# A two-layer decoder: routing and weight planes made inside the first chunk of each expert phase

## The chip, the cores and the metric

The kernel runs on one core of a Trainium2 chip. A time is the device time of one execution in microseconds (us). The kernel before took 1923.11 us (median of three runs, 1921.07 to 1924.34). In the text PE is TensorE, DVE is VectorE, ACT is ScalarE, POOL is GpSimd, and SP is SyncE, which issues all the large DMAs here.

## The reference

A decoder of two layers works on x of 32 sequences with 56 tokens and 128 features, in fp32. Each layer has a token mixer, a cross attention to a context of 1500 rows, and a mixture of experts, each followed by a residual and a layernorm:

```python
x = ln(x + attention0(x)); x = ln(x + cross0(ctx, x)); x = ln(x + experts0(x))
x = ln(x + state_space1(x)); x = ln(x + cross1(x, ctx)); x = ln(x + experts1(x))
# experts0: 8 experts, 512 hidden, top 2 of 8 logits
top, idx = top_k(x @ w_router.T, 2); w = softmax(top)
h = gelu(w_up[e] @ x + b_up[e]); y = sum_k w[k] * (w_down[idx[k]] @ h + b_down[idx[k]])
# experts1: 8 experts and a shared one, 256 hidden, sigmoid scores divided by their sum
y = shared(x) + sum_e w[e] * (silu(x @ gate_w[e]) * (x @ up_w[e])) @ down_w[e]
# cross1: 16 heads of 64; q.k of a head is xn @ (w_q[h] @ w_k[h].T) @ ctx.T
```

All experts are computed for all tokens, and the two chosen ones get their weight, the others zero.

## The kernel before, in words

The program is a row of phases, each a block of its own on all engines with its own semaphores; `run` goes to the next when every engine is through. They are setup, self attention, the first cross attention (`context_attention_phase`, names `ca_`, to 331.7 us), routing and experts of layer 0 (names `route_` and `moe_`, to 557 us), state space, the second cross attention (names `xa_`, to 1743 us), and routing and experts of layer 1. A **pair** is two sequences; the 16 pairs are taken in four **chunks** of four pairs (448 tokens) in the expert phases.

A product of the experts is three matmuls of fp32r operands: high by high, low by high, high by low, where high is the operand rounded by a copy and low is what is left (`split_product`, L1370 to L1372). So each weight has two planes, `up_hi` and `up_lo` and so on, and each activation too (`moe_x_lo` L1452, `moe_hid_lo` L1463).

`routing_phase` makes four things before the experts begin. DVE finds the two best of 8 logits for each token of all 16 pairs (L1121 to L1126), the weights (L1129 to L1140), and spreads them over the experts by one-hot products of 128x128 (L1141 to L1145). PE turns the table (L1163), it is stored to DRAM (L1080), and the expert phase reads it back spread over all partitions (`moe_spread`, L1335). ACT makes all the high planes (L1193), POOL the low planes of `up` (layer 0) or `gate` (layer 1) (L1097), DVE the other low planes (L1155). In layer 0 four 512 KB weights are loaded (L1074) and multiplied head by head to `key_query` and `value_out`, the **fold products** for the second cross attention (PE L1178, ACT L1201). In layer 1 SP loads the expert weights (L1078).

`expert_phase` runs over chunks and experts. PE makes the hidden tiles of expert e and then projects those of e-1. In layer 0 ACT computes gelu twice, once to fp32 and once rounded (L1610, L1614); in layer 1 silu, and DVE multiplies (L1511). DVE makes the low half of each tile, and `weigh` multiplies the projection by its weight out of PSUM (L1536, L1539). POOL adds the parts (L1310) and, for the chunk before, makes the rstd of the layernorm of the tail (L273, L278, L309, L314). In layer 0's first chunk DVE also finds a bound of `key_query` (L1472) and scales from it (L1481 to L1491), and POOL scales and splits `key_query` (`split_key_query`, L1287 to L1291) in four parts at e = 4 to 7. Each engine runs its list in order, and the order is what the code writes.

## Time and profile before

| what | value |
|---|---|
| median of three runs | 1923.11 us |
| the profiled execution, and its span | 1922.08 us, 1920.4 us |
| busy: PE, DVE, ACT, POOL | 1676.0, 1582.6, 1266.6, 923.8 us |
| routing of layer 0, from the first DVE operation to the first expert matmul | 333.30 to 354.98 us |
| routing of layer 1, the same | 1744.17 to 1764.58 us |
| experts of layer 0, of layer 1 | to 557 us, to 1920 us |
| the second cross attention | 633.7 to 1743 us |

The shares of the whole span are an average over unlike phases. The second cross attention is more than half of it, and the change touches only the loads at its start; so what counts is read from the stretches that the change touches: the end of the first cross attention, the two routings, the first chunks and the last chunk of layer 0.

### The profile page before, as it was taken

Reading aid. Unit: us, or ns where it says so; the run is one execution under the profiler, and the core shown is the slowest. Engines: PE = TensorE matmul, PEld = TensorE weight load, DVE = VectorE, ACT = ScalarE, POOL = GpSimd, SP = SyncE. Lnnn points to the kernel's source line nnn. Section 1 sums busy time; section 2 is a strip of 40 time slices with the busy share of each in tenths; the row PEclk is TensorE's granted clock in tenths of the full one; section 3 lists DMA queues with packets and bytes.
Section 4 is the critical chain, followed back from the end, with each engine's and each line's share of the span. In section 5 each row is a group of like instructions: output and inputs, shape, how many; then the busy total and the mean of one; then the engine's idle time right before and its main releaser. Section 6 shows DMA issues by size and latency. Waiting matters only on the chain. (4 is left out here: it accounts for less than half of the span.)

```text
span 1920.4 us, 34799 instructions
## 1 busy us (share of the span) xinstructions
PE 1676.0 (87%) x10393; PEld 1019.1 (53%) x10393; DVE 1582.6 (82%) x2949; ACT 1266.6 (66%) x2096; POOL 923.8 (48%) x721
## 2 busy tenths in 40 slices
PE   4887996889957589999999999999999999994997
PEld 2554665777732245445544544554554455453886
DVE  4985785877757699999999999999999999985887
ACT  2441332877722688878887887888788788864553
POOL 4640111363322774656657565565656657421333
PEclk9987998799977699999999999999999999997998
DMA  5202884211100399888898988988898898983231
GB/s 194 85 0 83 327 332 179 86 39 48 39 33 0 85 194 197 182 179 195 180 192 183 191 185 176 200 180 188 182 192 187 173 205 175 180 153 118 46 77 31
DMA packets 632267, 281.86 MB, mean 147 GB/s; under 512 B 601852, under 2 KB 606236, under 8 KB 631452
## 3 DMA queue, kind: packets, MB, share of 16 engines
q1 hardware_dynamic: 632204, 281.10, 63.1%
q8 instruction: 30, 0.49, 0.1%
q14 instruction: 33, 0.27, 0.0%
HBM read 129.02 MB, written 1.05 MB: 68 GB/s over the span
## 5 line engine op out<-in xcount | busy, mean ns | idle before, releaser
L2345 DVE SCALAR_TENSOR_TENSOR xa_h<-xa_psum,xa_rinv,xa_h 128x500 f16<-128x500 f32 x672 | 452.7, 729 | 0.9 <-ACT xa_h L2464 0.7
L2464 ACT ACTIVATE xa_h<-xa_psum,xa_rinv 128x1000 f16<-128x1000 f32 x448 | 370.6, 880 | 51.4 <-DVE xa_rinv L2336 51.1
L2448 ACT ACTIVATE xa_psum<-xa_psum,xa_bias,unscale_s 128x1500 f32<-128x1500 f32 x224 | 352.4, 1573 | 7.5
L2201 PE MATMUL xa_psum<-xa_c_hi,xa_q_hi 128*128 128x500 f16 x672 | 258.0, 384 | 56.5 <-DVE xa_h L2345 54.0
L2325 DVE TENSOR_REDUCE xa_psum<-xa_psum 128x1 f32<-128x1000 f32 x224 | 269.3, 1202 | 11.6 <-PE xa_psum L2203 11.5
L2226 PE MATMUL xa_psum<-xa_prT,xa_n_hi 128*128 128x512 f16 (+1 forms) x768 | 271.0, 353 | 3.4 <-issue 1.6
L2227 PE MATMUL xa_psum<-xa_prT,xa_n_hi 128*128 128x512 f16 (+1 forms) x768 | 270.9, 353 | 0.0
L2228 PE MATMUL xa_psum<-xa_prT,xa_n_lo 128*128 128x512 f16 (+1 forms) x768 | 270.8, 353 | 0.0
L2202 PE MATMUL xa_psum<-xa_c_lo,xa_q_hi 128*128 128x500 f16 x672 | 253.3, 377 | 0.0
L2203 PE MATMUL xa_psum<-xa_c_hi,xa_q_lo 128*128 128x500 f16 x672 | 253.1, 377 | 0.0
L2108 POOL TENSOR_SCALAR xa_ctxT<-xa_ctxT,scales 128x1500 f32<-128x1500 f32 x31 | 128.0, 4128 | 174.4 <-DMA xa_ctxT<-in_ctxT 174.0
L2329 DVE TENSOR_REDUCE xa_negmax<-xa_psum 128x1 f32<-128x512 f32 x224 | 154.9, 692 | 25.9
L2201 PEld LDWEIGHTS xa_psum<-xa_c_hi,xa_q_hi 128*128 128x128 f16 x672 | 65.0, 97 | 202.5 <-DVE xa_h L2345 183.4
L1463 DVE TENSOR_TENSOR moe_hid_lo<-moe_hid,moe_hid_hi 128x448 fp32r<-128x448 f32 x200 | 129.9, 675 | 34.0 <-ACT moe_hid_hi L1614 28.4
L2445 ACT ACTIVATE xa_bias<-xa_negmax,unscale_s 128x1 f32<-128x1 f32 x224 | 66.3, 296 | 132.1 <-DVE xa_negmax L2329 125.7
L2129 POOL TENSOR_SCALAR xa_ctxP<-xa_ctxP,scales 128x1536 f32<-128x1536 f32 x32 | 133.0, 4158 | 19.4 <-DMA xa_ctxP<-in_ctxP 19.4
L2226 PEld LDWEIGHTS xa_psum<-xa_prT,xa_n_hi 128*128 128x128 f16 x768 | 76.1, 99 | 91.6 <-issue 16.7
L1310 POOL TENSOR_TENSOR moe_acc<-moe_acc,moe_part 128x448 f32<-128x448 f32 x52 | 64.2, 1235 | 105.0 <-DVE moe_part L1539 53.7
L2228 PEld LDWEIGHTS xa_psum<-xa_prT,xa_n_lo 128*128 128x128 f16 x768 | 75.0, 98 | 70.2
L1610 ACT ACTIVATE moe_hid<-moe_psum,up_bias 128x448 f32<-128x448 f32 x128 | 84.0, 656 | 39.0 <-PE moe_psum L1372 34.4
L2227 PEld LDWEIGHTS xa_psum<-xa_prT,xa_n_hi 128*128 128x128 f16 x768 | 75.0, 98 | 65.2
L2203 PEld LDWEIGHTS xa_psum<-xa_c_hi,xa_q_lo 128*128 128x128 f16 x672 | 65.9, 98 | 77.7 <-issue 2.1
(327 smaller groups left out, 3669.6 us busy)
## 6 DMA issues: line engine op xcount, KB each, us to landing
ctxN<-in_ctxP SPq DMA_DIRECT2D x16, 1536.0 KB, 9.4
xa_ctxP<-in_ctxP SPq DMA_DIRECT2D x32, 768.0 KB, 4.3
ctxT<-in_ctxT SPq DMA_DIRECT2D x16, 1500.0 KB, 6.3
xa_ctxT<-in_ctxT SPq DMA_DIRECT2D x32, 750.0 KB, 4.8
moe_spread<-weight_rows SPq DMA_DIRECT2D x16, 1024.0 KB, 8.4
xa_prT<-xa_h SPq DMA_TRANSPOSE x192, 5.5
up<-in_F_up SPq DMA_DIRECT2D x1, 2048.0 KB, 7.9
down<-in_F_down SPq DMA_DIRECT2D x1, 2048.0 KB, 12.0
```

What stands on the lines that cost most here:

```text
L2129: pool.tensor_scalar(ctxP[:, :], ctxP[:, :], k.scales[:, 0:1], None, ALU.mult).then_inc(n_scaled, 1)
L2201: nc.tensor.matmul(out, qh, c_hi[:, b, a:z], start=True, stop=False)
L2202: nc.tensor.matmul(out, qh, c_lo[:, b, a:z], start=False, stop=False)
L2203: done = nc.tensor.matmul(out, ql, c_hi[:, b, a:z], start=False, stop=True)
L2226: nc.tensor.matmul(out, nh, ph, start=(kt == 0), stop=False)
L2227: nc.tensor.matmul(out, nh, pl, start=False, stop=False)
L2228: done = nc.tensor.matmul(out, nl, ph, start=False, stop=(kt == KT - 1))
L2325: nc.vector.tensor_reduce(psum[:, bank + 1, W:W + 1], psum[:, bank:bank + 2, 0:W], AX.XY, ALU.max)\
L2329: nc.vector.tensor_reduce(negmax[:, s % 2, :], flat_psum[:, top:top + 512], AX.X, ALU.max, negate=True)\
L2345: nc.vector.scalar_tensor_tensor(low, psum[:, bank + a:bank + z, 0:W], rinv[:, s % 2, :], high, ALU.mult, ALU.subtract).then_inc(h2_ready, 1)
L2448: nc.scalar.activation(psum[:, bank:bank + 3, 0:W], psum[:, bank:bank + 3, 0:W], ACT.Exp, bias=bias[:, s % 2, :], scale=k.unscale_s[:, :], ...
L2464: nc.scalar.activation(h[:, H_SLOT[s], 0, a * W:z * W].rearrange("p (a c) -> p a c", c=W), psum[:, bank + a:bank + z, 0:W], ACT.Identity, ...
```

## The change

`routing_phase` is gone, with its block and its clearing of semaphores, in both layers. Its work stands elsewhere:

- **Routing.** It is done on DVE inside the first chunk, four pairs at a time (`route(c)`), the first part ahead of the first hidden tiles, the others between experts. PE turns each part's 128x32 table between two experts and waits for it there. Each part is stored apart, the table in DRAM is ordered by chunk, so that `moe_spread` reads 8 KB in a row for each partition and half. In the first chunk `weigh` of an expert comes one expert later.
- **Planes.** In layer 0 DVE makes the high planes by copies of 128x512, in layer 1 ACT makes them (128x256), two experts ahead. POOL makes all low planes, four experts' before its loop and then three experts ahead of the add.
- **Fold products.** They are in the last three steps of the first cross attention; their weights are loaded during self attention.
- **Others.** `split_key_query` stands in the last chunk of layer 0 (e = 1 to 4), ahead of the tail's rstd. The bound and the scales stand at e = 4 and 5 of the first chunk. SP issues the expert weights of layer 1 at the start of the second cross attention.

```diff
+            def fold(g):
+
+                pe.wait_ge(exp_ready, this(PAIRS // PER - 1, PER, PER))
+                if g >= 4:
+                    pe.wait_ge(fold_kept, g - 3)
+                a, b = k.fold_weights[0:2] if g < FOLDS // 2 else k.fold_weights[2:4]
+                for j in range(4):
+                    h = 4 * (g % (FOLDS // 2)) + j
+                    rows, h = slice(h // 8 * DH1, (h // 8 + 1) * DH1), h % 8
+                    done = nc.tensor.matmul(psum[:, g % 4, j * D:(j + 1) * D], a[rows, h, :], b[rows, h, :],
+                                            start=True, stop=True)
+                done.then_inc(fold_ready, 1)
...
+            def low_plane(e):
+
+                for name, (source, hi, lo) in k.parts.items():
+                    pool.wait_ge(high_kept[name], e + 1)
+                    pool.tensor_tensor(flat(lo[:, e]), flat(source[:, e]), flat(hi[:, e]).bitcast(fp32), ALU.subtract)\
+                        .then_inc(low_kept[name], 1)
...
+                if first:
+                    for e in range(AHEAD + 1):
+                        low_plane(e)
                 for e in range(1, NE):
-                    if first and layer == 0 and e >= E - 4:
-                        split_key_query(e - (E - 4))
+                    if first and e + AHEAD < NE:
+                        low_plane(e + AHEAD)
+                    if end and layer == 0 and e <= 4:
+                        split_key_query(e - 1)
                     if e == 1:
...
+            store_weights(0)
+            sp.wait_ge(rows_stored, 16)
             for half in range(2):
                 load(0, half)
+            for c in range(1, CHUNKS):
+                store_weights(c)
+            sp.wait_ge(rows_stored, CHUNKS * 16)
...
+            def turn_weights(c):
+
+                pe.wait_ge(weights_ready, c + 1)
+                pe.wait_ge(turned_kept, c)
+                if layer == 0 and c == CHUNKS - 1:
+                    pe.wait_ge(top_ready, 1)
+                nc.tensor.transpose(psum[0:CK * E, 7, 384:512], k.expert_weights[:, c, :, :].rearrange("p e g -> p (e g)"),
+                                    k.ident[:, :]).then_inc(turned_ready, 1)
...
+            def between(e):
+
+                if e % 2 == 0 and e // 2 < CHUNKS:
+                    turn_weights(e // 2)
+                if layer == 0 and e == 5:
+                    pe.wait_ge(tops_ready, 1)
+                    pe.wait_ge(turned_kept, 3)
+                    for v in range(3):
+                        done = nc.tensor.transpose(psum[:, 7, v * 128:(v + 1) * 128],
+                                                   k.tops[:, v:v + 1].to_broadcast([128, 128]), k.ident[:, :])
+                    done.then_inc(tops_spread, 1)
...
+            def route(c):
+
+                pairs = range(c * CK, (c + 1) * CK)
+                g = slice(c * CK, (c + 1) * CK)
+                if layer == 1:
+                    find_best(pairs)
+                for p in pairs:
+                    done = nc.vector.max_index(index_u[:, p, :], best[:, p, :], scores[:, p, :])
+                step(done)
+                step(nc.vector.tensor_copy(index[:, g, :], index_u[:, g, 0:2]))
+                if layer == 0:
+                    w1 = inv
+                    if c == 0:
+                        dve.wait_ge(exp_ready, 1)
+                        step(nc.vector.tensor_scalar(total[:, :, :], e2[:, :, :], 1.0, None, ALU.add))
+                        step(nc.vector.reciprocal(inv[:, :, :], total[:, :, :]))
+                        step(nc.vector.tensor_tensor(w2[:, :, :], e2[:, :, :], inv[:, :, :], ALU.mult))
+                else:
+                    w1 = gap
+                    step(nc.vector.tensor_tensor(total[:, g, :], best[:, g, 1:2], best[:, g, 0:1], ALU.add))
+                    step(nc.vector.reciprocal(inv[:, g, :], total[:, g, :]))
+                    nc.vector.tensor_tensor(gap[:, g, :], best[:, g, 0:1], inv[:, g, :], ALU.mult).then_inc(route_done, 1)
+                    nonlocal routed
+                    routed += 1
+                    step(nc.vector.tensor_tensor(w2[:, g, :], best[:, g, 1:2], inv[:, g, :], ALU.mult))
+                for x, w in enumerate((w1, w2)):
+                    step(nc.vector.tensor_tensor(hot[:, x, :, :], k.expert_index[:, :].unsqueeze(1).to_broadcast([128, CK, E]),
+                                                 index[:, g, x:x + 1].to_broadcast([128, CK, E]), ALU.is_equal))
+                    step(nc.vector.tensor_tensor(products[:, x, :, :], hot[:, x, :, :],
+                                                 w[:, g, :].to_broadcast([128, CK, E]), ALU.mult))
+                nc.vector.tensor_tensor(k.expert_weights[:, c, :, :].rearrange("p e g -> p g e"), products[:, 0, :, :],
+                                        products[:, 1, :, :], ALU.add).then_inc(weights_ready, 1)
+
+            def keep_weights(c):
+
+                dve.wait_ge(turned_ready, c + 1)
+                nc.vector.tensor_copy(weights_T[:, c, :], psum[0:CK * E, 7, 384:512]).then_inc(turned_kept, 1)
+
+            def high_planes(e):
+
+                for name in k.parts:
+                    high(dve, nc.vector.tensor_copy, name, e)
+
+            def prepare(e):
...
             if layer == 0:
-                bound()
+                high(dve, nc.vector.tensor_copy, "up", 0)
+                x_low(0)
+                find_best(range(PAIRS))
+                nc.vector.tensor_tensor(gap[:, :, :], best[:, :, 1:2], best[:, :, 0:1], ALU.subtract).then_inc(gap_ready, 1)
+                high(dve, nc.vector.tensor_copy, "down", 0)
+                high_planes(1)
+            else:
+                nc.vector.tensor_tensor(biased[:, :, :], k.logits[:, :, :],
+                                        k.router_bias_row1[:, :].unsqueeze(1).to_broadcast([128, PAIRS, E]),
+                                        ALU.add).then_inc(biased_ready, 1)
+                x_low(0)
+                dve.wait_ge(exp_ready, 1)
+            route(0)
 
             def chunk(i, tail, first=False, end=False):
...
                 def hidden(e):
 
+                    if first and layer == 0 and e + 2 < NE:
+                        high_planes(e + 2)
...
-                    if first and layer == 0 and e == 2:
-                        find_scales()
-                    weigh(e - 1)
+                    if first:
+                        prepare(e)
+                        if e >= 2:
+                            weigh(e - 2)
+                    else:
+                        weigh(e - 1)
                 if not end:
                     x_low(i + 1)
+                if first:
+                    weigh(NE - 2)
                 weigh(NE - 1)
...
+
+            if layer == 0:
+                x_high(0)
+                act.wait_ge(gap_ready, 1)
+                nc.scalar.activation(e2[:, :, :], gap[:, :, :], ACT.Exp).then_inc(exp_ready, 1)
+            else:
+                high(act, copy, "gate", 0)
+                high(act, copy, "up", 0)
+                x_high(0)
+                act.wait_ge(biased_ready, 1)
+                nc.scalar.activation(scores[:, :, :], biased[:, :, :], ACT.Sigmoid).then_inc(exp_ready, 1)
+                high(act, copy, "down", 0)
+                high_planes(1)
 
...
+            for name, loads in k.expert_loads.items():
+                for array, dst in loads:
+                    sp.dma_start(dst, k.dram[array]).then_inc(k.expert_loaded[name], 16)
```

On DVE at the start of layer 0's experts, before, the one-hot products (`route_hot` and the next four) and the low planes of `down` precede everything of the first chunk:

```order
L1141 TENSOR_TENSOR route_hot<-expert_index,route_index 128x128
L1142 TENSOR_TENSOR route_biased<-route_hot,route_inv 128x128
L1143 TENSOR_TENSOR route_hot<-expert_index,route_index 128x128
L1144 TENSOR_TENSOR route_first<-route_hot,route_w 128x128
L1145 TENSOR_TENSOR expert_weights<-route_biased,route_first 128x16x8
L1155 TENSOR_TENSOR down_lo<-down,down_hi 128x512 x8
L1031 UNCONDITIONAL_BRANCH
L1440 UNCONDITIONAL_BRANCH
L1452 TENSOR_TENSOR moe_x_lo<-x_feat,moe_x_hi 128x448
L1468 TENSOR_REDUCE moe_bounds<-gamma 128x1
L1470 TENSOR_REDUCE moe_bounds<-beta 128x1
L1472 TENSOR_REDUCE tops<-key_query 128x1
```

On the same engine after the change, from the first part's weights on (`moe_products` are the one-hot products of four pairs, L1148 the high planes, L1468 the turned table's copy):

```order
L1460 TENSOR_TENSOR moe_products<-moe_hot,moe_w 128x32
L1462 TENSOR_TENSOR expert_weights<-moe_products 128x4x8
L1148 CAST up_hi<-up 128x512
L1148 CAST down_hi<-down 128x512
L1386 TENSOR_TENSOR moe_hid_lo<-moe_hid,moe_hid_hi 128x448 x4
L1468 COPY moe_weights_T<-moe_psum 32x128
L1148 CAST up_hi<-up 128x512
L1148 CAST down_hi<-down 128x512
L1386 TENSOR_TENSOR moe_hid_lo<-moe_hid,moe_hid_hi 128x448 x4
L1439 MAX_INDEX moe_index_u<-moe_best,logits 128x8 x4
L1441 CAST moe_index<-moe_index_u 128x8
L1458 TENSOR_TENSOR moe_hot<-expert_index,moe_index 128x32
```

The one row of low planes has left DVE, two high planes stand ahead of each expert's four subtractions, and small routing operations stand between the experts.

On POOL in layer 0's first chunk, before, from the first three adds (`moe_acc`) on:

```order
L1310 TENSOR_TENSOR moe_acc<-moe_acc,moe_part 128x448 x3
L1287 TENSOR_SCALAR key_query<-key_query,scales 128x512
L1289 CAST kq_hi<-key_query 128x512
L1291 TENSOR_TENSOR kq_lo<-key_query,kq_hi 128x512
L1310 TENSOR_TENSOR moe_acc<-moe_acc,moe_part 128x448
```

And after the change, from the second add on:

```order
L1197 TENSOR_TENSOR moe_acc<-moe_acc,moe_part 128x448
L1172 TENSOR_TENSOR up_lo<-up,up_hi 128x512
L1172 TENSOR_TENSOR down_lo<-down,down_hi 128x512
L1197 TENSOR_TENSOR moe_acc<-moe_acc,moe_part 128x448
L1172 TENSOR_TENSOR up_lo<-up,up_hi 128x512
L1172 TENSOR_TENSOR down_lo<-down,down_hi 128x512
L1197 TENSOR_TENSOR moe_acc<-moe_acc,moe_part 128x448 x3
L1197 TENSOR_TENSOR moe_mixed<-moe_acc,moe_part 128x8x56
```

The splits have gone. Ten low planes stand ahead of the first add, and two more ahead of each of the next three.

On POOL in the last chunk of layer 0, before (L273 and L278 are the tail's rstd, L309 and L314 that of the inner layernorm, L329 the store of a tail):

```order
L1310 TENSOR_TENSOR moe_acc<-moe_acc,moe_part 128x448
L273 TENSOR_TENSOR moe_var_eps<-moe_mean_var,eps 128x1
L278 TENSOR_TENSOR moe_rstd<-moe_var_eps,minus_half 128x1
L309 TENSOR_TENSOR moe_var_eps<-moe_mean_var,eps 128x1
L314 TENSOR_TENSOR moe_rstd<-moe_var_eps,minus_half 128x1
L329 COPY x_tok<-moe_xn 128x128
L1310 TENSOR_TENSOR moe_acc<-moe_acc,moe_part 128x448
```

And after the change, the same step:

```order
L1197 TENSOR_TENSOR moe_acc<-moe_acc,moe_part 128x448
L1162 TENSOR_SCALAR key_query<-key_query,scales 128x512
L1164 CAST kq_hi<-key_query 128x512
L1166 TENSOR_TENSOR kq_lo<-key_query,kq_hi 128x512
L273 TENSOR_TENSOR moe_var_eps<-moe_mean_var,eps 128x1
L278 TENSOR_TENSOR moe_rstd<-moe_var_eps,minus_half 128x1
L309 TENSOR_TENSOR moe_var_eps<-moe_mean_var,eps 128x1
L314 TENSOR_TENSOR moe_rstd<-moe_var_eps,minus_half 128x1
L329 COPY x_tok<-moe_xn 128x128
L1197 TENSOR_TENSOR moe_acc<-moe_acc,moe_part 128x448
```

The scaling, the cast and the subtraction of a quarter of `key_query` stand between the add and the rstd.

## Rows read from the trace of the kernel before

**Rows 1.** Busy time in two stretches: window, length, engines (instructions), PE clock, DMA, GB/s.

```profile
355.00:398.00 43.00, 42.90 (x203) 38.81 (x204) 33.65 (x50) 35.90 (x68) 19.44 (x14) 0.97 0.30 73
1764.60:1800.00 35.40, 34.94 (x163) 31.58 (x164) 26.80 (x46) 20.28 (x38) 7.75 (x7) 0.96 0.47 88
```

**Rows 2.** Timeline, routing of layer 0: start us, us, engine, line, operation, count, [idle before].

```profile
333.30 1.19 DVE L1121 MAX8 route_best<-logits 128x8 f32<-128x8 f32 x16 [1.55 <-PEq L73]
...
338.08 11.03 POOL L1097 TENSOR_TENSOR up_lo<-up,up_hi 128x512 fp32r<-128x512 f32 x8 [8.07 <-ACT up_hi L1193]
338.22 1.27 DVE L1141 TENSOR_TENSOR route_hot<-expert_index,route_index 128x128 f32<-128x128 f32 x1
...
354.98 0.74 PE L1370 MATMUL moe_psum<-moe_x_hi,up_hi 128*128 128x448 f32 x1 [3.13 <-DVE moe_x_lo L1452]
```

**Rows 3.** Groups by line and form, DVE, 346 to 348 and 354.5 to 398 us.

```profile
L1155 DVE TENSOR_TENSOR down_lo<-down,down_hi 128x512 fp32r<-128x512 f32 x3 | 5.1, 1751 | 0.0
...
L1463 DVE TENSOR_TENSOR moe_hid_lo<-moe_hid,moe_hid_hi 128x448 fp32r<-128x448 f32 x32 | 24.7, 793 | 8.2 <-ACT moe_hid_hi L1614 8.1
```

**Rows 4.** Timeline, DVE, clean subtractions and the nearest one-input operation (group, 558 to 632).

```profile
512.99 2.22 DVE L1463 TENSOR_TENSOR moe_hid_lo<-moe_hid,moe_hid_hi 128x448 fp32r<-128x448 f32 x4
...
L1851 DVE TENSOR_SCALAR ss_keep<-ss_decay 32x448 f32<-32x448 f32 x4 | 1.5, 381 | 3.8 <-ACT ss_decay L1899 3.8
```

**Rows 5.** Groups by line and form, POOL, 354.5 to 410 us.

```profile
L1287 POOL TENSOR_SCALAR key_query<-key_query,scales 128x512 f32<-128x512 f32 x4 | 9.6, 2390 | 0.0
L1310 POOL TENSOR_TENSOR moe_acc<-moe_acc,moe_part 128x448 f32<-128x448 f32 x6 | 8.0, 1326 | 23.8 <-DVE moe_part L1536 23.8
L1291 POOL TENSOR_TENSOR kq_lo<-key_query,kq_hi 128x512 f16<-128x512 f32 x4 | 5.4, 1338 | 0.3
L1289 POOL CAST kq_hi<-key_query 128x512 f16<-128x512 f32 x4 | 3.2, 792 | 0.3
```

**Rows 6.** Timeline, low half of x in later chunks, and PE's wait in chunk 1.

```profile
395.68 0.61 DVE L1452 TENSOR_TENSOR moe_x_lo<-x_feat,moe_x_hi 128x448 fp32r<-128x448 f32 x1
...
406.14 0.47 PE L1426 MATMUL moe_psum<-ident,moe_mixed 128*128 128x128 f32 x1 [3.48 <-POOL moe_mixed L1310]
...
445.94 0.62 DVE L1452 TENSOR_TENSOR moe_x_lo<-x_feat,moe_x_hi 128x448 fp32r<-128x448 f32 x1
...
492.66 0.61 DVE L1452 TENSOR_TENSOR moe_x_lo<-x_feat,moe_x_hi 128x448 fp32r<-128x448 f32 x1
...
1799.02 0.62 DVE L1452 TENSOR_TENSOR moe_x_lo<-x_feat,moe_x_hi 128x448 fp32r<-128x448 f32 x1
```

**Rows 7.** Timeline, DVE and POOL, the last chunk of layer 0.

```profile
523.14 0.35 DVE L295 TENSOR_SCALAR moe_xn<-moe_r,moe_mean_var,moe_rstd 128x128 f32<-128x128 f32 x1 [0.30 <-POOL moe_rstd L278]
...
517.97 1.15 POOL L1310 TENSOR_TENSOR moe_acc<-moe_acc,moe_part 128x448 f32<-128x448 f32 x1
522.29 0.19 POOL L273 TENSOR_TENSOR moe_var_eps<-moe_mean_var,eps 128x1 f32<-128x1 f32 x1 [3.17 <-DVE moe_mean_var L268]
```

**Rows 8.** Timeline, PE, the end of the first cross attention, and the folds.

```profile
324.54 0.45 PE L852 MATMUL ca_psum<-ident,ca_o_tok 128*128 128x128 f32 x1 [1.71 <-DVE logits L362]
329.70 0.46 PE L335 MATMUL ca_psum<-ident,ca_xn 128*128 128x128 f32 x1 [1.42 <-DVE logits L362]
...
338.67 5.87 PE L1178 MATMUL route_psum<-route_wkT,route_wqT 64*128 64x128 f32 x29 [7.22 <-DMA route_wkT<-in_L_wkT]
```

**Rows 9.** Timeline, layer 1: routing to the first matmul.

```profile
1744.17 0.29 DVE L1114 TENSOR_TENSOR route_biased<-logits,router_bias_row 128x128 f32<-128x128 f32 x1 [1.04 <-PEq L73]
1752.03 0.69 DVE L1142 TENSOR_TENSOR route_biased<-route_hot,route_gap 128x128 f32<-128x128 f32 x1
...
1749.76 6.44 POOL L1097 TENSOR_TENSOR gate_lo<-gate,gate_hi 128x256 fp32r<-128x256 f32 x9 [7.73 <-ACT gate_hi L1193]
...
1764.58 0.74 PE L1370 MATMUL moe_psum<-moe_x_hi,gate_hi 128*128 128x448 f32 x1 [9.04 <-DVE moe_x_lo L1452]
```

**Rows 10.** DMA issues, 350 to 372 us: KB each, median us to landing.

```profile
moe_spread<-weight_rows SPq DMA_DIRECT2D x2, 1024.0 KB, 11.4
```

More of the change, by code:

```diff
@@ L1205, in expert_phase, with step_and_folds @@
+            def step_and_folds(i, s):
+                step(i, s)
+                for g in FOLD_AT.get(drain(i, s), ()):
+                    keep_fold(g)
+            steps.run(act, step_and_folds)
 def expert_phase(k, layer):
@@ L1541, in chunk @@
                 hidden(0)
+                if first:
+                    prepare(0)
                 for e in range(1, NE):
@@ L1602, in chunk @@
                 for e in range(NE):
+                    if first and layer == 1 and e + 2 < NE:
+                        high_planes(e + 2)
                     for j in range(HT):
```

266 lines of the change are left out of this document (89 added, 177 removed).

## The prediction

> **What bounds the kernel now.** I read the slices of the span first: more than half of it is the second cross attention, which the change touches only by loads at its start. So I went to the stretches that change, and read each by its timeline, then the groups by line for prices, then busy time by window for what has slack. In layer 0 the routing runs from 333.30 us to the first expert matmul at 354.98, 21.7 us in which no expert matmul is done [rows 2]; in layer 1 from 1744.17 to 1764.58, 20.4 us [rows 9]. Behind them the first chunks are bound by PE: in layer 0 it is busy for 42.90 of 43.00 us, DVE for 33.65 and POOL for 19.44; in layer 1 PE for 34.94 of 35.40, DVE for 26.80 [rows 1]. DVE there waits 8.1 us for ACT's rounded tiles [rows 3]. The reader is to see a long stretch without matmuls, and next to it one in which DVE has some 9 us free and POOL more. The change moves the first into the second. The question is whether what is moved fits.
>
> **First chunk of layer 0.** I count on DVE, from its first routing operation at 333.30 to the end of its last weighting of the chunk. Before, the low half of the next x starts at 395.68 [rows 6] and one weighting of about 0.7 us follows, so the end is 397.0, or 63.7 us.
> After, DVE's list holds all it had in the chunk, 33.65 us [rows 1]. Of that, 32 subtractions took 793 ns each; where POOL is quiet four take 2.22 us, 555 ns each [rows 3, 4]. So 32 x 0.238 = 7.6 us of it is contention with POOL, and 26.0 is work.
> Routing joins. It took from 333.30 to the end of five products of 1.27 us begun at 338.22, so 11.3 us [rows 2]; a product of the same size without POOL beside it takes 0.29 [rows 9], so 11.3 - 5 x 0.98 = 6.4 us clean. Cut in four, six small operations become 24; 18 more at an estimated 0.2 us are 3.6, and four copies of the turned table 1.2: 11.2 us.
> The 16 high planes join. No such copy is in the trace on DVE. From below, the nearest row is a one-input operation on 448 columns, 0.381 us [rows 4]; from above, the clean subtraction scaled to 512 columns, 0.63. That is 6.1 to 10.1 us; I take 8.0, the middle. So DVE has 45.2 us of work.
> Then contention. POOL now makes 16 low planes at 1.41 us (11.03 for 8) [rows 2] and seven adds at 1.33 [rows 5], 31.9 us in all. The low price is that of the old first chunk: 7.6 us lost in 19.44 us of POOL, so 12.5. The high price is from the densest row: a subtraction beside a plane takes 1.75 us and not 0.63, so 1.12 us lost for each POOL operation [rows 3, 4], 23 x 1.12 = 25.8. I take 18, nearer the low price by a little, since some 10 us of DVE's list are weightings out of PSUM and searches, which no row shows to be slowed. With about 1 us of waits the sum is 45.2 + 18 + 1 = 64.2 us against 63.7: **+0.5**, from -7 (low contention and cheap copies) to +8.
> Put otherwise: PE starts its first matmul some 19 us earlier, and gives nearly all of it back by waiting for DVE's subtractions and for the low planes. What would be late next is the weight table: `moe_spread` lands 11.4 us after its issue [rows 10], and the first weighting is due about as soon as it can be there; I leave that in the range.
>
> **Chunk 1 of layer 0.** Before, chunk 1 lasts from 395.68 to 445.94, chunk 2 to 492.66: 50.3 and 46.7 us [rows 6]. The difference is the wait of PE for the last add, 3.48 us at 406.14 [rows 6], which stood behind the last split of `key_query`. The splits leave this place: **-3.4**, bounds -4.5 and -2.
>
> **Last chunk of layer 0.** A quarter of `key_query` costs POOL 2.39 + 0.79 + 1.34 = 4.5 us [rows 5], and stands ahead of the tail's rstd, for which DVE waits in each step already (0.30) [rows 7]; behind DVE's normalization wait its subtractions, and PE for those. POOL was idle for 3.17 us ahead of the rstd [rows 7], so it comes 1.3 us late in each of three steps (the first split has its place before the loop's tail). Of 4 us some is caught up in the tail: **+3.0**, bounds +1 and +5.
>
> **End of the first cross attention.** 29 fold matmuls took 5.87 us, 0.20 each, once their weights had landed [rows 8]. Twelve go into a wait of 1.71 us, 2.4 - 1.7 = +0.7; of the next 20, 12 go ahead of a transpose that waited 1.42 us, +1.0; the last eight wait for ACT's copies out of the same four banks and stand ahead of the last logits, +1.2 by estimate. **+2.9**, bounds +1.5 and +4.5.
>
> **First chunk of layer 1.** DVE had 26.80 us [rows 1]; routing clean and in four parts is 12 by the same reckoning; no copies, since ACT makes these planes. Beside planes of 0.72 us (6.44 for 9) a product took 0.69 and not 0.29 [rows 9], so 0.40 lost for each of 27 planes at most, 10.8. With 1.5 us for the sigmoid ahead, 51.1 us. Before, from 1744.17 to the end of the low x at 1799.02 and a weighting: 56.1. PE has 34.94 us of matmuls after a first wait of some 11 us for the first part's table, and the two bounds don't lie on each other; I give 2.5 us for that: **-2.5**, bounds -9 (no contention) and +4 (each plane its whole 0.72).
>
> **Loads.** The fold weights and the weights of layer 1 are issued where nothing waits for them soon: 0.
>
> Sum: 0.5 - 3.4 + 3.0 + 2.9 - 2.5 = +0.5 on the profiled execution's 1922.08, which is 1 us under the median of 1923.11. I predict **1923 us**, its own range 1919 to 1928.
>
> **Rivals.**
> A. *The ports are cheap.* DVE loses to POOL only what it lost in the old first chunk or less, and the copies run at the price of the one-input row; PE stays the bound behind a short start. For it: DVE's free time in both chunks [rows 1], and small operations that need little of SBUF. Against it: products slowed from 0.29 to 1.27 us by one POOL stream [rows 2, 9]. It gives -7 in layer 0, -9 in layer 1, and with the other terms 1922 - 16 + 2.5 = 1908; half of it is 1915.
> B. *DVE is blocked for each POOL operation.* One mechanism: a two-input operation on DVE and one on POOL don't overlap, so each plane and add costs DVE 1.12 us in layer 0 and 0.72 in layer 1. It decides from the point where DVE has no waits left to absorb it, about the second expert. It gives +8 and +4, the rstd in the last chunk its full +5, and 1922 + 8 - 3.4 + 5 + 2.9 + 4 = 1938; by three quarters of it, 1934. For it: the three subtractions of 1.75 us [rows 3]; against it: in the old chunk POOL's 19.44 us cost 7.6, not 19.
> The Trainium skill (SBUF — State Buffer, section "SBUF: two separate sides") says that DVE and GpSimd share a port pair by an exclusive lock for a whole instruction, taken by a GpSimd operation and by a DVE one with two SBUF inputs or in a two-port mode. The slowed subtractions agree with it, and the 7.6 us don't contradict it, as DVE was waiting anyway for part of POOL's time; by that rule the copies would be blocked too, which would speak for rival B.
> C. *A load is late.* The weight table of the first part reaches the first weighting too late, or 3.5 MB for layer 1 at the second cross attention's start hold up its first transposes. It would be some +6: 1928.
>
> **How the numbers follow.** Within 0.2% (3.8 us) is what a measurement of this kernel can tell from no change. Forecast 0.38, A (all between 1905 and 1918) 0.37, B 0.16, C 0.09. The forecast's own range gives 0.32 within, 0.02 faster and 0.04 slower; A 0.34 faster and 0.03 within; B slower; C 0.07 slower and 0.02 within. Faster 0.36, same 0.37, slower 0.27. The range reaches to A's end and B's three quarters: 1907 to 1934.
>
> **What would show it.** In the new profile: the first matmul about 3 us after the end of the first cross attention; DVE without idle time in both first chunks, its subtractions at 0.9 to 1.1 us on average; copies between 0.38 and 0.63; chunk 1 as long as chunk 2; DVE's waits for the rstd in the last chunk over 1 us in three steps; about 3 us more in the cross attention's end. The prediction is wrong if DVE has waits in the first chunk and PE has none (A), or if its subtractions there average over 1.2 us (B).

## The result, and the profile after

The changed kernel takes 1929.67 us (median of ten runs, 1926.58 to 1932.63), the kernel before 1922.76 (ten runs on the same chip). The ratio is 1.0035, 95% interval 1.0026 to 1.0045: **slower by about 7 us**. I had forecast 1923 us and no change. The wide range, 1907 to 1934, held the time; my own, 1919 to 1928, did not, and the slowdown was not forecast. The profiled execution took 1930.23 us, its span 1928.5, which is 8.1 us over the span before.

The timeline of DVE gives marks that both kernels have: the last reduction of the first cross attention, the first operation of the experts' phase, the low half of x in each chunk, the last logits. Those of the changed kernel:

```profile
336.97 0.18 DVE L991 TENSOR_REDUCE tops<-ca_tops 128x1 f32<-128x32 f32 x1
339.65 0.43 DVE L1148 CAST up_hi<-up 128x512 fp32r<-128x512 f32 x1 [2.50 <-PEq L73]
...
401.41 0.61 DVE L1375 TENSOR_TENSOR moe_x_lo<-x_feat,moe_x_hi 128x448 fp32r<-128x448 f32 x1
...
449.45 0.61 DVE L1375 TENSOR_TENSOR moe_x_lo<-x_feat,moe_x_hi 128x448 fp32r<-128x448 f32 x1
...
496.21 0.61 DVE L1375 TENSOR_TENSOR moe_x_lo<-x_feat,moe_x_hi 128x448 fp32r<-128x448 f32 x1
...
1747.24 0.17 DVE L362 COPY logits<-xa_psum 128x8 f32<-128x8 f32 x1 [1.60 <-PE xa_psum L358]
...
1806.42 0.62 DVE L1375 TENSOR_TENSOR moe_x_lo<-x_feat,moe_x_hi 128x448 fp32r<-128x448 f32 x1
```

Two marks of the kernel before that [rows 2, 6] don't have, the next-to-next-to-last logits on PE and the last logits on DVE:

```profile
322.47 0.36 PE L358 MATMUL ca_psum<-router,ca_xnT 128*128 128x8 f32 x2 [0.49 <-issue]
...
1742.96 0.17 DVE L362 COPY logits<-xa_psum 128x8 f32<-128x8 f32 x1 [1.39 <-PE xa_psum L358]
```

The last chunk ends where SP issues the next phase's first load (557.83 and 564.20 us), the state space where PE starts the second cross attention (635.35 and 641.95). All from one profile of each kernel, stage by stage in us:

| stage | before | after | difference | forecast |
|---|---|---|---|---|
| up to the next-to-next-to-last logits of the first cross attention | 322.47 | 321.49 | -1.0 | 0 |
| from there to the experts' first operation on DVE (layer 0) | 10.8 | 18.2 | **+7.3** | +2.9 |
| first chunk of layer 0, to the low x of chunk 1 | 62.4 | 61.8 | -0.6 | +0.5 |
| chunk 1 | 50.3 | 48.0 | -2.2 | -3.4 |
| chunk 2 | 46.7 | 46.8 | 0 | 0 |
| last chunk, to the next phase | 65.2 | 68.0 | +2.8 | +3.0 |
| state space | 77.5 | 77.8 | +0.2 | 0 |
| second cross attention, to its last logits | 1107.6 | 1105.3 | -2.3 | 0 |
| from there to the low x of layer 1's chunk 1 | 56.1 | 59.2 | **+3.1** | -2.5 |
| the rest | | | +0.7 | 0 |

The rows add up to the 8.1, but for rounding. Two of them carry the miss: the end of the first cross attention and the first chunk of layer 1. The terms that I had worked out most closely, layer 0's chunks, came out.

**The end of the first cross attention.** PE's timeline there, to be set against [rows 8]:

```profile
321.49 0.36 PE L358 MATMUL ca_psum<-router,ca_xnT 128*128 128x8 f32 x2 [0.49 <-issue]
321.78 2.60 PE L823 MATMUL ca_psum<-wkT,wqT 64*128 64x128 f32 x24
...
332.14 0.47 PE L335 MATMUL ca_psum<-ident,ca_xn 128*128 128x128 f32 x1
332.55 3.78 PE L823 MATMUL ca_psum<-wo,wvT 64*128 64x128 f32 x16
336.26 0.59 PE L358 MATMUL ca_psum<-router,ca_xnT 128*128 128x8 f32 x2
```

L823 are the folds. Before, PE stood idle between its short steps; now 24 records fill the first gap in 2.60 us, 0.108 each at a granted clock of 1.00 (2.4 GHz), and the next 40 run at about 0.2 us each, at a clock of 0.50 (1.2 GHz), from 327.4 to 336.3 without a gap but for the last transpose (L335), ahead of the last logits (L358). The whole is 64 records and not 32. Some 1.0 of the 7.3 us lies behind all this: DVE waits 2.50 us for the new phase, where it waited 1.55 [rows 2].

**Layer 0's first chunk.** Busy time by window (window, length, then PE, PEld, DVE, ACT, POOL with their counts, PE clock, DMA share, GB/s), the first row layer 0, the second layer 1:

```profile
339.60:401.00 61.40, 46.61 (x187) 39.24 (x187) 58.53 (x145) 36.61 (x67) 30.98 (x21) 0.86 0.13 49
1747.00:1806.00 59.00, 43.56 (x161) 36.71 (x161) 41.07 (x138) 31.16 (x68) 27.35 (x33) 0.78 0.15 55
```

In layer 0 DVE is busy for 58.5 of 61.4 us, where PE was the bound before [rows 1]. The groups of DVE there show what it pays:

```profile
L1386 DVE TENSOR_TENSOR moe_hid_lo<-moe_hid,moe_hid_hi 128x448 fp32r<-128x448 f32 x32 | 31.0, 1016 | 1.7 <-ACT moe_hid_hi L1648 1.6
L1148 DVE CAST down_hi<-down 128x512 fp32r<-128x512 f32 x8 | 6.3, 790 | 0.0
...
L1148 DVE CAST up_hi<-up 128x512 fp32r<-128x512 f32 x8 | 3.3, 416 | 2.5 <-PEq L73 2.5
```

A subtraction takes 1016 ns on average and not 793 [rows 3]; `up_hi`, made where POOL still waits for it, 416 ns, `down_hi`, made beside POOL's `up_lo`, 790.

**Layer 1's first chunk.** In the second row above neither PE nor DVE is full, and PE's mean granted clock is 0.78, where it was 0.96 before [rows 1]. POOL's timeline shows why PE has gaps:

```profile
1764.10 0.72 POOL L1172 TENSOR_TENSOR down_lo<-down,down_hi 128x256 fp32r<-128x256 f32 x1
1777.65 1.16 POOL L1197 TENSOR_TENSOR moe_acc<-moe_acc,moe_part 128x448 f32<-128x448 f32 x1 [12.84 <-DVE moe_part L1544]
1778.76 1.20 POOL L1172 TENSOR_TENSOR gate_lo<-gate,gate_hi 128x256 fp32r<-128x256 f32 x1
1779.92 1.10 POOL L1172 TENSOR_TENSOR up_lo<-up,up_hi 128x256 fp32r<-128x256 f32 x1
...
1791.53 1.16 POOL L1197 TENSOR_TENSOR moe_acc<-moe_acc,moe_part 128x448 f32<-128x448 f32 x1 [6.66 <-DVE moe_part L1544]
1792.64 1.19 POOL L1172 TENSOR_TENSOR gate_lo<-gate,gate_hi 128x256 fp32r<-128x256 f32 x1
```

POOL has made the planes of five experts by 1764.8, then waits 12.84 us for the part that it is to add, and only then makes the planes of the sixth; the same again at 1791.53 for the eighth. PE's timeline:

```profile
1766.52 0.28 PE L1327 MATMUL moe_psum<-ident,expert_weights 128*32 128x128 f32 x1 [2.19 <-DVE expert_weights L1462]
...
1777.11 0.28 PE L1327 MATMUL moe_psum<-ident,expert_weights 128*32 128x128 f32 x1 [1.41 <-DVE expert_weights L1462]
...
1781.12 0.71 PE L1268 MATMUL moe_psum<-moe_x_hi,gate_hi 128*128 128x448 f32 x1 [2.00 <-issue]
...
1794.99 0.71 PE L1268 MATMUL moe_psum<-moe_x_hi,gate_hi 128*128 128x448 f32 x1 [1.99 <-issue]
```

PE waits for the turned weights (L1327) and twice 2.0 us (1781.12, 1794.99). The profile names no releaser for these two, but each ends within 0.1 us of POOL's `up_lo` of that expert (1779.92 and 1.10, 1793.80 and 1.10). The matmul behind the wait takes 0.71 us where others behind a wait take 0.44, and the granted clock from 1781 to 1785 is 0.50, the lower of the two levels.

### The profile page after: what moved, and what is told of

Its sections match the earlier page's. It is cut to its first block and busy times, and to the rows that moved or that the text cites. A ratio compares the mean times of both kernels' runs of the same rounds, so it can differ in the third digit from the quotient of the medians.

```text
span 1928.5 us, 34847 instructions
## 1 busy us (share of the span) xinstructions
PE 1685.7 (87%) x10399; PEld 1024.7 (53%) x10399; DVE 1591.2 (83%) x2994; ACT 1258.9 (65%) x2079; POOL 951.8 (49%) x747
## 3 DMA queue, kind: packets, MB, share of 16 engines
HBM read 129.02 MB, written 1.05 MB: 67 GB/s over the span
## 5 line engine op out<-in xcount | busy, mean ns | idle before, releaser
L2358 DVE TENSOR_REDUCE xa_psum<-xa_psum 128x1 f32<-128x1000 f32 x224 | 269.3, 1202 | 11.0 <-PE xa_psum L2236 10.8
L2362 DVE TENSOR_REDUCE xa_negmax<-xa_psum 128x1 f32<-128x512 f32 x224 | 154.9, 691 | 25.8
L1386 DVE TENSOR_TENSOR moe_hid_lo<-moe_hid,moe_hid_hi 128x448 fp32r<-128x448 f32 x200 | 137.6, 722 | 23.8 <-ACT moe_hid_hi L1648 18.1
L2260 PEld LDWEIGHTS xa_psum<-xa_prT,xa_n_hi 128*128 128x128 f16 x768 | 75.0, 98 | 65.2
```

What stands on the lines that cost most here:

```text
L1386: nc.vector.tensor_tensor(hid_lo[:, e % 2, j, :], hid[:, u % HR, :], hid_hi[:, e % 2, j, :].bitcast(fp32), ALU.subtract).then_inc(lo_ready, 1)
L2260: nc.tensor.matmul(out, nh, pl, start=False, stop=False)
L2358: nc.vector.tensor_reduce(psum[:, bank + 1, W:W + 1], psum[:, bank:bank + 2, 0:W], AX.XY, ALU.max)\
L2362: nc.vector.tensor_reduce(negmax[:, s % 2, :], flat_psum[:, top:top + 512], AX.X, ALU.max, negate=True)\
```

## Experiments

Stages were read from each profile by the marks above, so edits in different phases could share a kernel. How far a stage moves of itself: layer 0's first chunk took 61.8, 61.8, 61.5 and 60.2 us in four kernels with the same code there, and 53.3 and 55.9 in two others that share theirs; layer 1's took 59.2, 59.2, 59.1 and 57.2 in four, and 51.0, 52.8 and 51.9 in three others. Under 2.5 us in layer 0 and 2 us in layer 1 is therefore no finding. Even the start of the first cross attention's end moved from 318.4 to 323.9 us among the changed kernels.

**Folds left out.**

```diff
-        FOLD_AT = {3: (0, 1, 2), 4: (3, 4, 5), 5: (6, 7)}
+        FOLD_AT = {3: (), 4: (), 5: ()}
...
+            pool.memset(k.key_query[:, :, :], 0.01)   # and value_out, at the phase's start
```

> The changed kernel without the fold products in the first cross attention: key_query and value_out are filled by POOL with a constant at that phase's start, so the products are left out. Theory (the folds are 64 matmul records, not 32, and PE runs through them in the phase's last 10 us): the expert phase of layer 0 starts on DVE at 332.3 to 333 us and not 339.65, all later stages keep their length, about -7 us against the changed kernel, 1923 us. Rival (the end is late because ACT's copies and the longer wait for the phase's end cost, or because the fold weights' loads slow the phases before): the start moves by less than 3 us.

Measured: from the next-to-next-to-last logits to the experts' first operation 11.0 us, not 18.2 (before: 10.8); ratio to before 1.0015 (1.0004 to 1.0026), 1924.31 us. The folds cost 7.1 us there, the theory's 7; without them the phase's end and its waits together cost what they did before. The experts began at 330.1, earlier than expected, because the cross attention's end started 2.4 us earlier in this run, within what that start moves of itself. The whole kernel shows less than the stage: by the two ratios it gained some 4 us, and their intervals leave room for 0 to 8.

**Folds in pairs.** Lower and upper row half in turn, four groups in the first gap:

```diff
-        FOLD_AT = {3: (0, 1, 2), 4: (3, 4, 5), 5: (6, 7)}
+        FOLD_AT = {3: ((0, 2), (1, 3)), 4: ((4, 6),), 5: ((5, 7),)}
...
+                for j in range(4):
+                    for g in two:          # rows 0 to 63, then rows 64 to 127, another bank
```

> The folds in another order: a head of the lower 64 rows and one of the upper 64 rows in turn, into two banks, and four groups, not three, in the first of the three steps. Theory (PE's time for 64 records sets the end): if two records on the two row halves overlap, the fold time halves and DVE starts the expert phase at 334 to 336 us, -4 to -6 us; if they do not overlap, only the fourth group in the earlier gap counts, 0 to -1.5 us. Rival (ACT's copies set the end): no change either way, within 0.7 us.

```profile
324.20 2.06 PE L826 MATMUL ca_psum<-wkT,wqT 64*128 64x128 f32 x32
...
329.08 1.16 PE L826 MATMUL ca_psum<-wo,wvT 64*128 64x128 f32 x16
...
331.03 1.16 PE L826 MATMUL ca_psum<-wo,wvT 64*128 64x128 f32 x16
332.12 0.39 PE L358 MATMUL ca_psum<-router,ca_xnT 128*128 128x8 f32 x2
```

32 records take 2.06 us, 0.064 each where they took 0.108, both at a granted clock of 1.00. The next 32 take 1.16 us for 16, 0.073, where they took 0.2; here the clock stayed up (the logits behind them take 0.39 us and not 0.59). The stage takes 11.9 us: 6.3 of the 7.3 are back, with all 64 records. 1923.97 us, ratio 1.0009 (0.9997 to 1.002). That the clock stays up is not a gift of the pairs: in eight kernels with them, the stage took 11.9 us in four and 13.2 to 13.6 in four, in which these records ran at 0.50, as in this kernel of a later experiment (planes four experts ahead):

```profile
323.93 2.08 PE L826 MATMUL ca_psum<-wo,wvT 64*128 64x128 f32 x16
```

So 5 to 6 us are back. The Trainium skill (TensorEngine Tiling (Array Packing), section "Overview") says that a contraction of up to 64 rows underuses the array, and that splitting the array into independent tiles then gives up to twice the speed; 0.108 to 0.064 is 1.7 times here.

**High planes on ACT in layer 0.**

```diff
-                    if first and layer == 0 and e + 2 < NE:   # DVE
-                        high_planes(e + 2)
...
-                    if first and layer == 1 and e + 2 < NE:   # ACT
+                    if first and e + 2 < NE:
```

> In layer 0 ACT makes the high planes, as it does in layer 1, and DVE none. Theory (DVE is the bound of layer 0's first chunk: 58.5 us busy of 61.4, 9.6 of them the 16 copies): the chunk from DVE's first operation to the low half of the next x goes from 61.8 to 52 to 56 us, -6 to -9 us in all, 1922 us. Rival (PE's waits for the table and the low planes set it): under 3 us gained.

Measured: 58.4 us for the chunk, 3.3 gained; 1926.35 us, ratio 1.0024 (1.0011 to 1.0037). Of the 3.3, some 0.4 is the mark: the first copy, which was DVE's first operation, is gone. Between the two expectations, nearer the rival. DVE loses 9.6 us of copies, but is busy only 6.8 us less (52.1 and not 58.9): POOL's planes then fall on other operations of DVE (the one-hot comparisons, `moe_hot`, go from 0.32 to 0.57 us on average; the subtractions go from 1.02 to 0.96 only). And DVE's wait for ACT's tiles grows from 1.7 to 5.2 us, since ACT now makes the planes too. So the contention in part moves rather than goes, and ACT takes a share of the gain.

**Low planes filled with zeros.**

```diff
-                    pool.tensor_tensor(lo, source, hi, ALU.subtract)
+                    pool.memset(lo, 0.0)
```

> POOL fills each low plane with zeros where it would subtract, so the low planes of the weights are left out; the waits, the order and the number of POOL's operations stay. Theory (in layer 0 the two-input operations of DVE and POOL hold each other up): layer 0's first chunk falls from 61.8 to 46 to 50 us, DVE's subtractions average under 0.75 us and not 1.02. For layer 1 the theory is that the order of POOL's list (planes behind adds) and PE's waits for the table set the time, so its first chunk falls by under 2.5 us from 59.2; the rival, contention as in layer 0, says 5 us or more there.

Layer 0's first chunk took 52.8 us, layer 1's 48.0, in one execution of 1910.32 us. DVE's subtractions and copies in layer 0 (first fence), and its subtractions in layer 1 in this kernel (second) and in the changed one (third):

```profile
L1385 DVE TENSOR_TENSOR moe_hid_lo<-moe_hid,moe_hid_hi 128x448 fp32r<-128x448 f32 x32 | 19.4, 647 | 5.8 <-ACT moe_hid_hi L1647 5.7
L1148 DVE CAST down_hi<-down 128x512 fp32r<-128x512 f32 x8 | 7.5, 939 | 0.0
```

```profile
L1385 DVE TENSOR_TENSOR moe_hid_lo<-moe_hid,moe_hid_hi 128x448 fp32r<-128x448 f32 x24 | 14.3, 622 | 1.6 <-ACT moe_hid_hi L1631 0.5
```

```profile
L1386 DVE TENSOR_TENSOR moe_hid_lo<-moe_hid,moe_hid_hi 128x448 fp32r<-128x448 f32 x18 | 11.8, 681 | 1.0
```

In layer 0 the subtractions fall from 1016 to 647 ns: contention is what the planes cost there. The chunk stays some 3 us longer than I had said; the copies of `down` are still held up beside the fills (939 ns and not 416, 4.2 us in eight), which I had not counted. In layer 1 the chunk falls by 11 us, far beyond my number, and beyond what the rival's contention can give: the subtractions fall only from 681 to 622 ns, and all of DVE's work from 41.5 to 37.1 us, in a chunk in which DVE had 18 us to spare. The edit had a second effect that I had left out: a fill takes 0.31 us where a subtraction takes 0.72 to 1.2, so POOL's list is shorter and PE waits less for planes. This run can't tell order from length; the one after next can.

**Layer 1 as before, with paired folds.** The old routing phase and expert phase for layer 1 alone, the weights loaded early.

```diff
-    expert_phase(k, 1)
+    old_routing_phase(k, 1)
+    k.clear_semaphores()
+    old_expert_phase(k, 1)
```

> Paired folds, and layer 1's routing and experts as before the change (a routing phase of its own, ACT, POOL and DVE planes ahead of the first chunk), only its weights are loaded early as in the changed kernel. Layer 1 is read from the last logits of the cross attention to the low half of the next x. Theory (making the routing and the planes inside the chunk costs PE gaps and the half clock): 52 to 56 us, not 59.2, as in the kernel before (56.1) less its wait for the weights (3.5). Rival (layer 1 lost by something outside: the memory layout, the loads): 58 us or more.

Measured: 54.6 us and not 59.1; 1920.01 us, ratio 0.9988 (0.9977 to 0.9998). So the loss sits in what the change made of the chunk, not in the loads. With the loads early it stands 1.5 us under the kernel before, which by the measure above is no finding.

**Planes four experts ahead in layer 1; the later turn in layer 0; the split behind the rstd; paired folds.**

```diff
-        AHEAD = 3
+        AHEAD = 4 if layer == 1 else 3
...
-                        between(e)          # PE, layer 0: moved behind project(e - 1)
...
-                        split_key_query(e - 1)   # POOL, last chunk: moved behind tail(e + 1, 1)
```

> Paired folds, and three edits whose stages don't overlap. Layer 1: POOL's planes four experts ahead, not three. Theory (PE waits twice 2.0 us for planes that stand behind an add, then runs at the half clock): 59.2 falls to 53 to 57; rival (DVE and POOL hold each other up): over 58. Layer 0: PE turns the weights behind the projection, not ahead of it. Theory (DVE is the bound there): within 1.5 us of 61.8; rival (PE's waits for the table set it): under 59. Last chunk of layer 0: the split of key_query behind the tail's rstd. Theory (the rstd is late by the split): 67.9 falls to 65 to 67; rival (the added POOL work itself): within 0.5.

Layer 1's first chunk took 51.0 us and not 59.1. POOL's timeline: the planes of the sixth expert (1759.47) now come before the add (1768.39), which waits alone.

```profile
1759.47 0.87 POOL L1177 TENSOR_TENSOR gate_lo<-gate,gate_hi 128x256 fp32r<-128x256 f32 x1 [3.76 <-ACT gate_hi L1612]
1760.31 0.73 POOL L1177 TENSOR_TENSOR up_lo<-up,up_hi 128x256 fp32r<-128x256 f32 x1
1761.00 0.73 POOL L1177 TENSOR_TENSOR down_lo<-down,down_hi 128x256 fp32r<-128x256 f32 x1
1768.39 1.16 POOL L1202 TENSOR_TENSOR moe_acc<-moe_acc,moe_part 128x448 f32<-128x448 f32 x1 [6.66 <-DVE moe_part L1551]
1769.51 1.21 POOL L1177 TENSOR_TENSOR gate_lo<-gate,gate_hi 128x256 fp32r<-128x256 f32 x1
```

```profile
1738.00:1790.00 52.00, 38.20 (x165) 32.86 (x166) 43.78 (x140) 31.13 (x68) 29.39 (x34) 0.88 0.17 63
```

PE's two waits of 2.0 us are gone, its clock is 0.88 and not 0.78, and 51.0 us hold what took 59.1. In the changed kernel 52 of the chunk's matmuls ran at the lower level, 31 of them straight behind the two waits; here 20 do. At 0.37 us from one start to the next and not 0.20, 31 of them and the two waits make 9.3 us, of which 8.1 came back. The subtractions on DVE are slower than in the changed kernel (754 and not 681 ns), so contention rose while the time fell: the order was the cause. Layer 0: 59.6 and not 61.5. That is beyond the theory's 1.5, but the same code as before this edit took 60.2 to 61.8, so nothing is shown to be gained. Last chunk: 67.3 and not 67.8, so the rival: taking the split out of the rstd's way gives only 0.5. 1913.46 us, ratio 0.9965 (0.9953 to 0.9978).

**The later turn in both layers, ACT's planes in layer 0, paired folds.**

```diff
-                    if first:
-                        between(e)
                     tail(e, 0)
                     project(e - 1)
                     tail(e, 2)
+                    if first:
+                        between(e)
```

> Paired folds; ACT makes the high planes in layer 0 too; and PE turns the weights behind the projection in both layers. Layer 1: if PE's waits for the table (5.5 us in four) and the half clock behind them are what costs, 59.2 falls to 54 to 57; if the waits only move elsewhere, over 58. Layer 0: 58.4 with ACT's planes alone; if PE's waits for the table are what is left, 53 to 56; if DVE and POOL hold each other up still, over 57.

Layer 1 57.6, layer 0 58.7; 1918.51 us, ratio 0.998 (0.9969 to 0.9992). In layer 1 it lies in between and within what the stage moves of itself; in layer 0 the later turn adds nothing to ACT's planes (58.4 with them alone). So PE's waits for the table are not what costs in layer 0; in layer 1 this run can't tell.

**No planes on POOL in layer 0.** ACT's high planes, DVE's low ones, on top of four experts ahead, paired folds and the later turn.

```diff
+                    if first and layer == 0 and e + 2 < NE:   # DVE
+                        low_plane(e + 2, ("up", "down"))
...
-                    if first and e + AHEAD < NE:              # POOL
+                    if first and layer == 1 and e + AHEAD < NE:
```

> In layer 0 POOL makes no planes: ACT makes the high ones, DVE the low ones, two experts ahead; the rest as in the run with four experts ahead in layer 1 and paired folds, with PE turning the weights behind the projection in both layers. Theory (DVE and POOL hold each other up in layer 0's first chunk): DVE has more instructions and less time, subtractions of hidden tiles average 0.60 to 0.75 us, the chunk falls from 59 to 50 to 54. Rival (DVE's own work is the limit): 16 subtractions of 0.63 us more, 58 us or more. Layer 1: 51.0 with four experts ahead alone; 49 to 51 with the later turn if the two gains add, over 51.5 if they get in each other's way.

```profile
L1391 DVE TENSOR_TENSOR moe_hid_lo<-moe_hid,moe_hid_hi 128x448 fp32r<-128x448 f32 x32 | 19.8, 656 | 4.0 <-ACT moe_hid_hi L1664 4.0
L1496 DVE TENSOR_TENSOR down_lo<-down,down_hi 128x512 fp32r<-128x512 f32 x8 | 7.4, 922 | 0.0
L1496 DVE TENSOR_TENSOR up_lo<-up,up_hi 128x512 fp32r<-128x512 f32 x8 | 5.4, 681 | 2.6 <-ACT up_hi L1618 2.6
```

```profile
333.00:387.00 54.00, 43.97 (x191) 37.01 (x192) 48.78 (x147) 43.85 (x83) 6.43 (x5) 0.92 0.15 60
```

Layer 0's first chunk took 53.3 us. The run to set it against is the one before it, in which ACT has the high planes already: 58.7 us. From there DVE has 16 subtractions more (12.8 us) and yet is busy for less, 48.0 us over the chunk itself and not 52.7, since its subtractions of tiles take 656 ns and not 967; POOL is busy for 5.7 us and not 28.0. This is the contention shown from the other side: work added to DVE, the fuller of the two, and less time. Layer 1: 53.1, no gain from the later turn. 1908.14 us, ratio 0.9929 (0.9916 to 0.9941).

**One more ahead in both layers.**

```diff
-        AHEAD = 3
+        AHEAD = 5 if layer == 1 else 4
```

> Paired folds, PE turns the weights behind the projection in layer 0; POOL's planes four experts ahead in layer 0 and five in layer 1. Layer 1: if the planes behind the adds were all that PE waited for, nothing is left to gain, 50.5 to 51.5; if planes made ahead of the adds now hold up the adds and so the weighting, 52 to 56. Layer 0: DVE is the bound, so within 1 us of 59.6; rival (PE waits for planes there too): under 58.

Layer 1 51.3, layer 0 60.4; 1914.61 us, ratio 0.9965 (0.9952 to 0.9978). As the theory says: past the fourth nothing is left there, and in layer 0 planes made earlier change nothing that can be told.

**All of it together**, and the same with the turn where the change has it.

> What the runs point to, together: paired folds; in layer 0 ACT's high and DVE's low planes and the turn behind the projection; in layer 1 POOL's planes four experts ahead and the turn where the change has it; the split of key_query behind the rstd. If the stages add as they were read apart (53.3 in layer 0's first chunk, 51.0 in layer 1's): about 2 us under the run before it, 1906 us, ratio to the kernel before 0.991 to 0.993. Rival (the clock's state at a phase's start moves a stage by 2 us): 1908 or more.

> The same, but PE turns the weights ahead of the projection in layer 0 too, as the change has it. Theory (with DVE's time freed, PE's waits for the table are what is left there): layer 0's first chunk 54.5 to 57 and not 53.3. Rival (the later turn only moves the wait to DVE's copy of the table, as it did in layer 1): 51 to 53.

Layer 0's first chunk 55.9 with the later turn, 53.0 with the early one; layer 1's 52.8 and 51.9 with the same code as the 51.0 above. 1910.70 us, ratio 0.9929 (0.9913 to 0.9946), and 1908.33 us, ratio 0.9917 (0.99 to 0.9934). The first time is the rival's. Its layer 0 is the code that took 53.3 above; DVE is busy for 48 us in all three chunks, but PE's granted clock is 0.85 in the one of 55.9 us and 0.92 and 0.91 in the others. So the stages don't add to the last microsecond, the clock moves them by 2 us and more, and where PE turns the table decides nothing that these runs can tell. The versions without POOL's planes in layer 0 take 0.7 to 0.8% less than the kernel before; the better order in layer 1 and the paired folds are part of that.

## Why the prediction was wrong, point by point

**End of the first cross attention, +2.9: mis-sized, the first step that failed.** "29 fold matmuls took 5.87 us, 0.20 each" read the records of [rows 8] as the products themselves. A product of fp32 operands leaves two records here, and that row was only the first 29 of 64. So at that price 13 us of PE work, not 6.4, went into gaps of under 4 us. With 64 records, each at what it took, the same reckoning gives 24 x 0.108 - 1.7 = +0.9 for the first gap, and 40 x 0.2 less the 1.4 us of the second and 0.7 us of the third, +5.9: +6.8, where 7.3 was measured and 7.1 went with the folds. The clock level of each part is taken from the result; the forecast had no row for it.

**First chunk of layer 0, +0.5: right, -0.6, and for the reason given.** The subtractions lost 32 x (1.016 - 0.555) = 14.8 us, the copies of `down` 8 x 0.37 = 3.0, together 17.8, where I had put 18 [rows 3, 4]. No row fixed that 18 between 12.5 and 25.8, so to meet it so closely was in part luck. The copies cost 0.42 us clean, near the lower end. Both turns of the experiment agree: without POOL's reading the chunk takes 52.8, with the work moved to DVE 53.0 to 55.9. By the Trainium skill's rule (SBUF — State Buffer, section "SBUF: two separate sides": one port pair for DVE and GpSimd, locked for a whole instruction, by a DVE operation in a two-port mode too) copies in such a mode would be held up as well; 790 against 416 ns agrees.

**Chunk 1, -3.4: -2.2,** within its bounds. PE's wait for the last add is gone. That 1.3 us more than chunk 2 remain is an idle PE just behind the mark, ahead of the first chunk's last projections; chunk 2 has no such wait:

```profile
401.60 0.45 PE L1268 MATMUL moe_psum<-moe_hid_hi,down_hi 128*128 128x448 f32 x1 [1.41 <-issue]
```

What PE waits for there was not tried.

**Last chunk, +3.0: +2.8, right in size, but not by the order that I gave as the reason.** DVE does wait 1.05 us for the rstd, in two steps and not three, where it waited 0.30 [rows 7]:

```profile
521.79 0.35 DVE L295 TENSOR_SCALAR moe_xn<-moe_r,moe_mean_var,moe_rstd 128x128 f32<-128x128 f32 x1 [1.05 <-POOL moe_rstd L278]
...
529.09 0.35 DVE L295 TENSOR_SCALAR moe_xn<-moe_r,moe_mean_var,moe_rstd 128x128 f32<-128x128 f32 x1 [1.04 <-POOL moe_rstd L278]
```

But with the split behind the rstd only 0.5 us came back. Between these two lines POOL is busy for 6.99 of 7.30 us; in such a step before it was busy for 2.80 of 6.13, and with the split behind the rstd for 6.91 of 7.22. So the length of POOL's list sets the step, wherever in it the split stands. DVE's subtractions are slower beside it too (749 and not 661 ns on average in that chunk), but DVE is busy for only 5.87 of the 7.30 us.

**First chunk of layer 1, -2.5: +3.1, the second step that failed.** "The two bounds don't lie on each other; I give 2.5 us for that" added up DVE's work and put one guess on top for PE. It had no term for the order of POOL's list. The rows of the order showed adds and planes taking turns there, if only for layer 0. In layer 1 an add, which waits for a weighting that comes one expert later than before, stands ahead of planes that PE needs next. The gaps are short, 2.0 us each, but the matmuls behind them ran at the lower clock level, and of the 8.7 us by which PE's 34.94 us of matmuls grew to 43.6, 5.3 lie there; the rest lies at the chunk's start, behind a wait for the table, and in the turns. Planes one expert more ahead take the loss away (51.0 to 53.1 us in five kernels, one of them with two more), which is what I had forecast and more. Of the signs that I had named, DVE without idle time came in layer 0's first chunk only; here it was busy for 41.5 of 59.2 us.

**The second cross attention, 0: -2.3.** It took 1105.1 to 1106.3 us in all the kernels that load layer 1's weights early, and 1107.6 in the one profile before. Why was not tried.

**The rivals.** The second one (DVE blocked for each operation of POOL) was right in kind for layer 0, at 17.8 us and not its 25.8, and had a price in the sum already. In layer 1, where I gave it +4, the sign came out but the mechanism did not: DVE lost some 4 us there against the run with fills, and had more than that to spare. The first (cheap ports) is ruled out for layer 0. The late load did not occur. The weight table's load in layer 0, DMA issues of the changed kernel (count, KB each, median us to landing), to be set against [rows 10]:

```profile
moe_spread<-weight_rows SPq DMA_DIRECT2D x2, 1024.0 KB, 5.6
```

It took 5.6 us where it took 11.4; its rows are now 8 KB long, which may be why.

## What to carry to other kernels

Before adding matmuls to a gap, count their records and not the lines of the code: fp32 products left two each here, and two with 64 rows ran at once when lower and upper halves alternated. When work is moved into a loop, write down for each in-order engine what stands ahead of the item that another engine needs next, and how long its whole list is against the step; a sum of busy times over a chunk shows neither. Moving work from a full engine to an idle one can gain nothing if the two hold each other up: here the chunk was 3 to 6 us shorter with the low planes given back to the fuller engine (53.0 to 55.9 us against 58.4 and 58.7).

## What the runs showed of the hardware

- Two fp32 products of 64 rows, on the lower and the upper row half, overlap: 0.064 us for a record and not 0.108 at the same granted clock.
- A DVE copy of 128x512 from fp32 to fp32r takes 0.42 us with POOL quiet, 0.79 us on average beside POOL's subtractions and 0.94 on average beside its fills, which read no tile; a 128x16 operation on one input took 1.21 us beside a subtraction of POOL's, where it takes 0.18 alone. DVE's subtractions of two inputs took 1.02 us beside POOL's subtractions and 0.65 beside its fills.
- The same code of layer 1's first chunk took 51.0, 51.9 and 52.8 us, with 20, 27 and 34 of its matmuls at the lower clock level. The length of a wait alone did not decide it. Behind a wait of 2.43 us in the kernel of 51.0 us the next matmul took 0.44 us, at a granted clock of 1.00, and behind one of 2.44 us in that of 52.8 us, with the same code, 0.71, at 0.50:

```profile
1778.37 0.29 PE L1334 MATMUL moe_psum<-ident,expert_weights 128*32 128x128 f32 x1 [2.43 <-DVE expert_weights L1469]
1778.93 0.44 PE L1273 MATMUL moe_psum<-moe_hid_hi,down_hi 128*128 128x448 f32 x1 [0.28 <-issue]
```

```profile
1775.97 0.40 PE L1334 MATMUL moe_psum<-ident,expert_weights 128*32 128x128 f32 x1 [2.44 <-DVE expert_weights L1469]
1776.53 0.71 PE L1273 MATMUL moe_psum<-moe_hid_hi,down_hi 128*128 128x448 f32 x1 [0.17 <-issue]
```
